# A decoder layer: layer one's attention scores computed by row halves of the array, with a new deal of PSUM banks

## The diff under test

In layer one the contraction of a score matmul is packed in half of the array's rows. Each half (partitions 0 to 63 and 64 to 127) holds three slots of 16 rows for two of the four heads, and four rows more for the maxima. A group's scores for one block of queries and keys are then two matmuls of half the columns, one on each half of the rows, each into a bank of its own. The rows used are 48 (52 with the maxima) of each half where they were 96 (104) of the whole. The mask's matmuls stay at all 128 rows: four of 256 columns in place of two of 512.

The banks are dealt anew for both layers: banks 0 and 1 for the second part of the maxima, banks 4 and 5 for the large part of the exponential (1024 columns, now first), and banks 2 and 3 for both small parts, columns 0 to 255 of each read by VectorE and 256 to 511 by ScalarE. ScalarE's second exponential waits until VectorE has read its part of the shared banks. TensorE begins a step's scores once both exponentials of the group before are read, makes all scores, then all masks, and then the items that stood between the two parts. The weights of q and k are put in the new row order by 12 copies of ScalarE ahead of TensorE's first matmul, k's padding on GpSimd takes 4 instructions for each batch where it took 8, the stacking of q is 6 transfers for each batch, and some positions in the list of steps move by a step or two.

```diff
+MBANK, SBANK, EBANK = 0, 2, 4
...
-TURN_AT = ((0, 0), (0, 0), (1, 1))
-Q1_AT = (2, 9, 18)
+TURN_AT = ((0, 0), (0, 0), (0, 0))
+Q1_AT = (1, 9, 18)
...
-READY = (0, 5, 14, 15, 29, 38, 40, 39)
+READY = (0, 4, 13, 15, 26, 38, 40, 37)
...
@@ queue of SyncE: stacking of layer one's q
+                if a == 0:
+                    for part, slots in ((high, HI1), (low, LO1)):
+                        if part is low:
+                            sp.wait_ge(*copied(*piece))
+                        for i in slots:
+                            for r in range(0, P, HALF):
+                                sp.dma_start(place[r + SUB * i:r + SUB * i + SUB, :],
+                                             part[r:r + HALF, buf, :, :].rearrange("p c s -> p (c s)").bitcast(F32))\
+                                  .then_inc(s_qst[a][b], 16)
+                    return
...
@@ ScalarE, ahead of its first item
+            act.wait_ge(s_wqkv, 16)
+            for c in range(KC):
+                for r in range(2):
+                    copy(wq_rows[:, c, P * r:P * r + P].rearrange("p (d w) -> p d w", d=D1),
+                         wqkv[:, c, 0:E].rearrange("p (d r w) -> p r d w", d=D1, r=2)[:, r])
+                    for n in range(2):
+                        w = wqkv[:, c, E + n:E + G1 * D1:2].rearrange("p (d r j) -> p r d j", d=D1, r=2)[:, r]
+                        last = copy(wk_rows[:, c, n, HALF * r:HALF * r + HALF].rearrange("p (i d j) -> p i d j", i=4, j=2),
+                                    w[:, None, :, :].to_broadcast([P, 4, D1, 2]))
+            last.then_inc(s_rows, 1)
...
@@ ScalarE, in each step
                 n = line.pass2.get(s)
                 if n is not None:
-                    act.wait_ge(s_p2, 2 * n + 1)
+                    act.wait_ge(s_p2, 2 * n + 2)
                     if n >= 2:
                         act.wait_ge(s_pv, n - 1)
-                    act.activation(probs[:, n % 2, 0, :], ps[:, 3, :], ACT.Exp).then_inc(s_exp, 1)
+                    act.activation(probs[:, n % 2, 0:2, :], ps[:, EBANK:EBANK + 2, :], ACT.Exp).then_inc(s_exp, 1)
                 for it in line.items.get((s, 1), []):
                     copy_item(it)
                 if n is not None:
-                    act.wait_ge(s_p2, 2 * n + 2)
-                    act.activation(probs[:, n % 2, 1:3, :], ps[:, 4:6, :], ACT.Exp).then_inc(s_exp, 1)
+                    if s in line.pass1:
+
+                        act.wait_ge(s_max, 2 * line.pass1[s] + 1)
+                    act.activation(probs[:, n % 2, 2, :].rearrange("p (x c) -> p x c", x=2), ps[:, SBANK:SBANK + 2, S:2 * S],
+                                   ACT.Exp).then_inc(s_exp, 1)
                 before = line.pass2.get(s - 1)
                 if before is not None:
...
@@ VectorE, in each step
+                    def maximum(u, src):
+
+                        if a == 0:
+                            dst = m[:, u, :, g % RUN].rearrange("p (x j) -> p x j", x=2)
+                            src = src.rearrange("p x (j k) -> p x j k", j=2)
+                        else:
+                            dst, src = m[:, u, :, g:TILES:4], src.rearrange("p x (j k) -> p j x k", j=2)
+                        dve.tensor_reduce(dst, src, AX.X, ALU.max, negate=True).then_inc(s_max, 1)
+
                     dve.wait_ge(s_p1, 2 * n + 1)
+                    maximum(0, ps[:, SBANK:SBANK + 2, 0:S])
...
+                    maximum(1, ps[:, MBANK:MBANK + 2, :])
...
@@ TensorE: scores and mask
             def hide(bank, width, cols):
 
-                blk = ps[:, bank, :].rearrange("p (h k) -> p h k", k=width)[:, :, cols]
-                return mm(blk, identb[:, :], mask[:, None, :].to_broadcast([P, 512 // width, P]), False, True)
+                blk = ps[:, bank, 0:2 * width].rearrange("p (h k) -> p h k", k=width)[:, :, cols]
+                return mm(blk, identb[:, :], mask[:, None, :].to_broadcast([P, 2, P]), False, True)
 
             def scores_max(n, part):
 
 
                 a, b, g = GROUPS[n]
-                place = place_of(a, b)
-                q = q_stack[0:SUMS, place, :, :]
-                k = k_heads[0:SUMS, place, :, :]
-                if a == 0:
-                    t = g // RUN
-                    for bank, qb, kb in ([(0, 0, 0)], [(1, 1, 0), (2, 1, 1)])[part]:
-                        last = mm(ps[:, bank, :], q[:, g, P * qb:P * qb + P],
-                                  k[:, HG * t:HG * t + HG, P * kb:P * kb + P], True, qb != kb)
-                    last = hide(2 * part, P, slice(0, P))
-                elif part == 0:
-                    for x in range(2):
-                        last = mm(ps[:, 0, S * x:S * x + S], q[:, g + 4 * x, 0:P],
-                                  k[:, 2 * g + G1 * x:2 * g + G1 * x + 2, 0:P], x == 0, False)
-                    last = hide(0, P, slice(0, P))
-                else:
-                    for x in range(2):
-                        mm(ps[:, 1 + x, :], q[:, g + 4 * x, P:S], k[:, 2 * g + G1 * x:2 * g + G1 * x + 2, :], True, False)
-                        last = hide(1 + x, S, slice(P, S))
+                q, k = q_stack[:, place_of(a, b), :, :], k_heads[:, place_of(a, b), :, :]
+                cols, keys = (slice(0, P), slice(0, P)) if part == 0 else (slice(P, S), slice(0, S))
+                for x in range(2):
+                    bank = SBANK + x if part == 0 else MBANK + x
+                    if a == 0:
+                        rows, tile, heads = slice(HALF * x, HALF * x + PAIRS), g, slice(2 * (g // RUN), 2 * (g // RUN) + 2)
+                    else:
+                        rows, tile, heads = slice(0, SUMS), g + 4 * x, slice(2 * g + G1 * x, 2 * g + G1 * x + 2)
+                    mm(ps[:, bank, 0:S if part == 0 else 2 * S], q[rows, tile, cols], k[rows, heads, keys],
+                              True, False)
+
+            def hide_later(part):
+
+                for x in range(2):
+                    last = hide(SBANK + x, P, slice(0, P)) if part == 0 else hide(MBANK + x, S, slice(P, S))
                 last.then_inc(s_p1, 1)
 
             def scores_exp(n, part):
 
                 a, b, g = GROUPS[n]
-                place = place_of(a, b)
-                rows = slice(0, SUMS + 2 * HPT[a])
-                q = q_stack[rows, place, :, :]
-                k = k_heads[rows, place, :, :]
-                if a == 0:
-                    t = g // RUN
-                    for bank, qb, kb in ([(3, 0, 0)], [(4, 1, 0), (5, 1, 1)])[part]:
-                        last = mm(ps[:, bank, :], k[:, g, P * kb:P * kb + P], q[:, RUN * t:RUN * t + RUN, P * qb:P * qb + P])
-                else:
-                    for x in range(part, part + 1):
+                q, k = q_stack[:, place_of(a, b), :, :], k_heads[:, place_of(a, b), :, :]
+                cols, keys = (slice(P, S), slice(P, S)) if part == 0 else (slice(0, S), slice(0, P))
+                for x in range(2):
+                    bank, at = (SBANK + x, S) if part == 0 else (EBANK + x, 0)
+                    if a == 0:
+                        t, jj, ap = pair_of(g)
+                        rows = slice(HALF * x, HALF * x + PAIRS + HPT[a])
+                        tiles = slice(RUN * t + 2 * ap, RUN * t + 2 * ap + 2)
+                        last = mm(ps[:, bank, at:2 * S], k[rows, 2 * t + jj, keys], q[rows, tiles, cols])
+                    else:
+                        rows, n_cols = slice(0, SUMS + 2 * HPT[a]), (2 * S - at) // 2
                         for j in range(2):
-                            last = mm(ps[:, 3 + x, S * j:S * j + S], k[:, 2 * g + G1 * x + j, 0:P],
-                                      q[:, g + 4 * x, :])
-                    for u in range(HG if part == 1 else 0):
-                        last = mm(ps[:, 5, P * u:P * u + P], k[:, 2 * g + G1 * (u // 2) + u % 2, P:S],
-                                  q[:, g + 4 * (u // 2), P:S])
+                            last = mm(ps[:, bank, at + n_cols * j:at + n_cols * j + n_cols],
+                                      k[rows, 2 * g + G1 * x + j, keys], q[rows, g + 4 * x, cols])
                 last.then_inc(s_p2, 1)
...
@@ TensorE, in each step
+                        pe.wait_ge(s_qst[a][b], stacked(a))
+                        pe.wait_ge(s_pad, pads_until(a, b) - (2 if a == 0 else 0))
                     elif a == 0 and g == RUN:
-                        if b == 0:
-                            pe.wait_ge(s_qst[0][0], 16 * SLOTS * 2)
                         pe.wait_ge(s_pad, pads_until(a, b))
-                    if m >= 1:
-                        pe.wait_ge(s_max, 2 * m - 1)
+                if n is not None and (n,) in order["negmax"]:
+
+                    pe.wait_ge(s_nst[order["negmax"][n,]], neg_stacked(n))
+                if m is not None or n is not None:
+                    if begun[0] >= 1:
+
+                        pe.wait_ge(s_max, 2 * begun[0] - 1)
+                    if begun[1] >= 1:
+                        pe.wait_ge(s_exp, 2 * begun[1])
```

(112 more changed lines are left out.)

68 lines of the change are left out of this document (25 added, 43 removed), and 14 rows, old and new, of the table CHAIN.

## What the kernel has to compute

```python
# x: (4, 256, 256) float32
def layer_one(X, Wq, Wk, Wv, Wo):          # 32 query heads, 8 key/value heads, D = 8
    q = (X @ Wq).reshape(b, s, 32, 8).transpose(0, 2, 1, 3).reshape(b, 4, 8, s, 8)
    k = (X @ Wk).reshape(b, s, 8, 8).transpose(0, 2, 1, 3)
    v = (X @ Wv).reshape(b, s, 8, 8).transpose(0, 2, 1, 3)
    scores = einsum('bagsd,bgtd->bagst', q, k) / sqrt(8)
    probs = softmax(where(causal, scores, -inf), axis=-1)
    return einsum('bagst,bgtd->bagsd', probs, v) ... @ Wo
x = x + layer_one(layernorm(x))
x = x + layer_two(layernorm(x), ctx)       # 16 heads, D = 16, keys and values from ctx, causal
x = x + moe(layernorm(x))                  # 8 experts, top 2, plus a shared expert, width 176
```

## Where the time went without the edit

| | |
|---|---|
| median of 3 runs | 400.65 us (400.56 to 402.13) |
| the profiled execution | 400.92 us, its span 399.2 us |
| PE busy | 361.6 us (91%) |
| PEld (weight load) busy | 258.1 us (65%) |
| DVE busy | 237.0 us (59%) |
| ACT busy | 190.7 us (48%) |
| POOL busy | 182.1 us (46%) |
| chain that ended last, by engine | PE 58%, DVE 16%, issue 13%, POOL 9%, ACT 2%, DMA 1% |

### One profiled run, no edit

How to read it: one execution, slowest core, us unless ns; L and a number is a source line. 1 busy time by engine, 2 the same in 40 slices (tenths; PEclk the granted TensorE clock), 3 DMA queues, 4 the chain that set the end, 5 groups by cost and what they waited for, 6 DMA issues and landing times.

```text
span 399.2 us, 6863 instructions
## 1 busy us (share of the span) xinstructions
PE 361.6 (91%) x2455; PEld 258.1 (65%) x2466; DVE 237.0 (59%) x523; ACT 190.7 (48%) x382; POOL 182.1 (46%) x253
## 2 busy tenths in 40 slices
PE   7789999999989999899689989579999968999995
PEld 7443656565556566476467767356888856888884
DVE  6975565558755875566256765764664564644442
ACT  1211656656555665654124667343444624454441
POOL 3480725554293393555432635423347234344531
PEclk9986999999999999999857999758999989999999
DMA  4635055267305509250540000000000000100001
GB/s 145 191 59 117 8 79 164 65 159 103 89 5 81 82 6 127 36 80 4 81 79 2 4 6 2 0 2 1 1 2 0 2 0 0 55 1 2 0 2 54
DMA packets 9330, 18.87 MB, mean 47 GB/s; under 512 B 1104, under 2 KB 3584, under 8 KB 9296
## 3 DMA queue, kind: packets, MB, share of 16 engines
q1 hardware_dynamic: 8144, 12.37, 18.3%
q10 hardware_dynamic: 1152, 6.05, 4.8%
HBM read 7.50 MB, written 1.05 MB: 21 GB/s over the span
## 4 chain that ended last, share of the span: by engine, by line
PE 58%; DVE 16%; issue 13%; POOL 9%; ACT 2%; DMA 1%; DVEq 0%; POOLq 0%; ACTq 0%
PE ps L1042 36%; PE ps L1048 17%; POOL xn L653 5%; DVE neg_row L946 2%; POOL up_half L632 2%; DVE neg_row L943 2%; PE ps L1114 2%; PE ps L1069 2%; POOL down_half L638 2%; DVE newton L212 1%; DVE newton L213 1%; DVE stats L816 1%; DVE rstd L214 1%; DVE low L898 1%; DVE o_norm L972 1%
## 5 line engine op out<-in xcount | busy, mean ns | idle before, releaser
L622 POOL TENSOR_SCALAR_AFFINE_SELECT probs<-probs 128x512 f32<-128x512 f32 (+1 forms) x112 | 64.5, 590 | 92.5 <-ACT probs L749 73.4
L1048 PE MATMUL ps<-x_half,up_half 128*128 128x512 f32 (+1 forms) x312 | 80.9, 410 | 3.5 <-POOL up_half L632 3.5
L1048 PEld LDWEIGHTS ps<-x_half,up_half 128*128 128x128 f32 (+1 forms) x312 | 58.2, 192 | 18.0 <-issue 3.0
L632 POOL TENSOR_TENSOR up_half<-up_s,up_half 128x512 fp32r<-128x512 f32 (+1 forms) x26 | 33.8, 1299 | 76.4 <-ACT up_half L660 76.4
L1042 PE MATMUL ps<-q_stack,k_heads 104*128 104x512 f32 (+2 forms) x224 | 68.6, 400 | 0.0
L1042 PE MATMUL ps<-k_heads,q_stack 96*128 96x512 f32 (+1 forms) x160 | 64.1, 466 | 2.8 <-DVE neg_row L943 1.5
L749 ACT ACTIVATE probs<-ps 128x1024 f32<-128x1024 f32 x48 | 49.2, 1024 | 35.0 <-PE ps L1042 34.4
L943 DVE TENSOR_REDUCE neg_row<-ps 128x4 f32<-128x1024 f32 x32 | 39.2, 1224 | 31.8 <-PE ps L1042 31.8
L590 POOL TENSOR_SCALAR k_heads<-k_rep,head_mask 104x256 fp32r<-104x256 f32 (+1 forms) x48 | 34.6, 740 | 23.2 <-DVE k_rep L892 21.1
L1048 PE MATMUL ps<-down_half,hid_half 128*128 128x256 f32 (+1 forms) x312 | 44.9, 294 | 0.0
L1042 PE MATMUL ps<-probs,v 128*32 128x256 f32 (+1 forms) x768 | 41.4, 333 | 1.6 <-ACT flat L660 1.0
(11 more groups left out here) (112 smaller groups left out, 496.5 us busy)
## 6 DMA issues: line engine op xcount, KB each, us to landing
q_stack<-high SPq DMA_DIRECT2D x14, 256.0 KB, 4.9
up_s<-in_w_up ACTq DMA_DIRECT2D x4, 792.0 KB, 4.2
k_rep<-high SPq DMA_DIRECT2D x8, 256.0 KB, 5.3
q_stack<-low SPq DMA_DIRECT2D x7, 256.0 KB, 6.0
down<-in_w_down ACTq DMA_DIRECT2D x2, 768.0 KB, 4.9
res<-in_x SPq DMA_DIRECT2D x4, 256.0 KB, 4.7
k_rep<-low SPq DMA_DIRECT2D x4, 256.0 KB, 6.2
out<-res SPq DMA_DIRECT2D x4, 256.0 KB, 2.3
```

Of the source, the lines that this page charges most:

```text
L622: pool.affine_select(out=blk, in_=blk, compare_op=ALU.is_ge, fill=0.0, base=0, pattern=[[0, 512 // width], [1, P]], channel_multiplier=-1)\
L632: pool.tensor_tensor(lo, w, hi, ALU.subtract).then_inc(s_uplo, 1)
L1048: last = pe.matmul(dst, a, b, start=start and k == 0, stop=stop and k == len(todo) - 1, **more)
```

## A guess before measuring

The prediction took TensorE, full in layer one, as the bound. From 400.65 us it took 14 us for layer one's steps, added 1 us for layer two and 3 us for the start: about 391 us, range 382 to 400 us.

## Measured

The kernel now needs 3.9% more time.

The changed kernel takes 417.35 us (median of 4, 415.16 to 418.48) against 401.39 us: slower, ratio 1.039 with a 95% interval of 1.032 to 1.045. Its profiled execution has a span of 413.4 us against 399.2. (Two of the kernels that follow ran slower at a lower clock in half of their runs or more: the one with every pair on the same half of the rows is told by its other two runs, and the old scores in the relaxed order, 406.41 us over all ten runs of which six were such, by the ratio of the other four.)

The account below looks back on a forecast made before the run.

Parts of the forecast that it names:

- TensorE sets the pace in layer one: Layer one, 70 to 110 us: TensorE busy 39.64 of 40 us at full clock, other engines 14 to 22 us spare.
- matmuls on separate halves of the rows overlap: Layer one's six score matmuls per step: side by side they cost half, 0.81 us less, counted as 0.6 us.
- 0.4 to 0.5 us is kept in each of 32 steps of layer one: Layer one: steps with an item go from 4.30 to about 3.8 us, saving about 14 us over some 32 steps.
- the one chain that the prediction priced: Next scores wait for both exponentials; the small one (0.60 us) waits for the item's copy and VectorE's first maximum (0.69 us).
- the forecast 2.9 us: Layer one: a step without an item comes to about 2.9 us by the chain of new waits.
- layer two loses 1 us: Layer two: matmuls no fewer and steps get the same waits, counted as 1 us lost.
- the start costs 3 us: Start: twelve weight copies, the third early transpose and first steps with VectorE idling between maxima cost about 3 us.
- The rival that the prediction named: Shared banks tie engines into one loop: steps keep 4.3 us, layer two's grow, about 405 us; slower given 0.10.

Follow-up runs that it names:

- the old scores in the relaxed order: Kernel before with the new order, but flips, their copies and first masks early, small exponential ahead of other items' copies; wait for both exponentials kept: ratio 1.000.
- the relaxed kernel: Changed kernel with flips, their copies and first masks early, small exponential ahead of other items' copies; row halves, banks, wait for both exponentials kept: 407.18 us.

## Review

### Why the prediction was wrong

It forecast 391 us, faster with a chance of 0.80, and the kernel takes 417.4 us.

- That TensorE sets the pace in layer one, and that matmuls on separate halves of the rows overlap: right. The eight score matmuls of a step take 0.91 us, where the six larger ones before took about 6 x 0.27 = 1.6 us (five matmuls of 512 columns in 1.35 us, from 88.85 to 90.20 us in the kernel before). With every pair put on the same half, so that none overlap, they take 1.58 us and the kernel about 435.5 us. The Trainium skill, "TensorE: Matmul & The Clock Gate", section "The mechanism", has matmuls on different row groups run at once; this trace agrees.
- That 0.4 to 0.5 us is kept in each of 32 steps of layer one, 14 us in all: the step that failed. Between groups 0 and 31 layer one lost 7.1 us. Over the 17 steps from group 0 to 17, all at full clock, 2.7 us was kept, 0.16 us a step, because TensorE waited 7.5 us there, 0.44 us a step, where it had waited 0.2 us in all. The small exponential, the one chain that the prediction priced, makes 3.3 us of that. Overlooked was that the flips (the transposes of results) moved next to the product with the values. Both use one bank, and the flip's copy stands behind ScalarE's 1.02 us exponential: 2.2 us. A step without an item does take the forecast 2.9 us (2.94 from 71.52 to 74.46), but such a step took 3.09 us before (62.41 to 65.50), so 0.15 us was kept in it. In the 14 steps from group 17 to 31 9.8 us was lost, at a mean clock of 0.82 against 1.00.
- That layer two loses 1 us: mis-sized. Its matmuls have the same columns as before, and its 11 steps from group 36 to 47 took 45.0 us against 38.9, 6.1 us more. It pays for the new order without cheaper scores, most of it at the flip's copy: 6.9 us of waits in 8 places where it was 1.0 us in 2. With both chains relaxed the same steps took 41.4 us.
- That the start costs 3 us: mis-sized. Group 0's product with the values begins 6.3 us later. The weight copies are not it: ScalarE is done with them at 6.94 us, and TensorE's first product with the weights begins at 9.82 us against 9.44. The first score matmul begins at 20.90 us against 18.35, the mean clock from 20 to 30 us is 0.50 against 0.84, and up to group 0 TensorE waits 3.9 us for VectorE's maxima against 1.8.
- The clock was not in the sum at all, and by an estimate it is the largest term. TensorE spends 75.2 us at half clock against 48.7. Two executions of the kernel before give a price: 398.76 us at a mean clock of 0.948 and 404.58 us at 0.931 are 5.8 us for 14.3 us more at half clock, 0.41 us for each. Two of the changed kernel, 415.16 us at 0.909 and 418.48 us at 0.900, give the same. By it the 26.5 us more cost about 11 of the 14.2 us between the two spans. The extra half clock lies in the start and between groups 17 and 31; from group 31 to 36 there is less of it (mean clock 0.99 against 0.80), and this stretch became 4.3 us shorter. The price does not hold everywhere: two executions of the relaxed kernel, 406.37 us at 0.926 and 407.45 us at 0.910, differ by 1.1 us for 13.1 us.
- The rival that the prediction named was that the shared banks tie VectorE, ScalarE and TensorE into one loop. Such a loop is what held TensorE back, but it does not need the sharing: with the old banks and the new order the kernel before loses as well, and with the shared banks and a relaxed order the changed one wins back 10.2 us. The rival's 405 us was too low, and a slower kernel had been given a chance of 0.10.

The main cause is the new order of work. Put on the kernel before, with its own scores and banks, it makes 442.0 us of 402.6 with the flips behind other items, and 416.1 us of 401.9 with the flips early. In the changed kernel it holds back TensorE through two chains that cover for each other. With the flips early alone the time stayed at 417.4 us, because the wait for the small exponential rose from 7.5 to 16.8 us. With the small exponential ahead of all the items' copies alone it rose to 428.2 us. With both chains relaxed, and the first masks early, it fell to 407.2 us, row halves, banks and the wait for both exponentials unchanged. The Trainium skill, "TensorEngine Tiling (Array Packing)", section "PSUM Bottleneck", says that tiling speeds up the matmuls and not the reading of their results; here TensorE waited for readers whose durations had not changed (1024, 600 and 693 ns).

TensorE then ran at half clock more, and what it had to do took 1.8 times as long there. From the timeline of the changed kernel, the scores, masks and flip of a step at full clock (111.25 to 112.61 without the flip) and at half clock (117.41 to 119.81):

```profile
111.25 0.39 PE L1086 MATMUL ps<-q_stack,k_heads 52*128 52x256 f32 x2 [0.48 <-ACT probs L784]
...
112.61 0.38 PE L1157 MATMUL ps<-ident,o_raw 128*128 128x128 f32 x2
...
116.39 1.08 PE L1114 MATMUL ps<-ident,xn 128*128 128x128 f32 x4 [2.13 <-POOL xn L681]
117.41 0.58 PE L1086 MATMUL ps<-q_stack,k_heads 52*128 52x256 f32 x2
...
119.81 0.63 PE L1157 MATMUL ps<-ident,o_raw 128*128 128x128 f32 x2
```

Scores and masks took 1.36 us and then 2.40 us. That the clock is part of the loss is supported by the kernel with the product with the values made twice: about 38 us more work, 23.6 us less at half clock, and only 7.7 us more time. That the new waits are what brings the clock down is argued and not shown: at 116 us it fell behind a wait for GpSimd that the kernel before has too.

What stays open is the last 5 us, and why the cheaper scores are worth so little. In the same relaxed order the kernel with row halves has a ratio of 1.014 and the one with the old scores 1.000, and their profiled spans are 405.2 and 401.5 us. The start is more than the whole of that difference: the row halves reach group 0 at 48.9 us against 44.2, with about 24.4 against 10.6 us at half clock, and take 356.3 us from there against 357.3. What in the start costs it (the order of the first score steps, the earlier transposes, the wait for all of the first stacked q) no run separated. Nor was it separated whether the lighter work of TensorE lowers its clock from group 0 to 31 (about 17.4 us at half clock against 3.9).

### What to carry to other kernels

When work is taken off the engine that sets the pace, look next at the chains that its order had kept apart: which neighbours share a bank, and what the engine that frees the bank does first. Two chains that end at nearly the same time have to be relaxed together, since undoing one of them can show nothing. Price the new waits for every stage, also for those that get the order without the saving. And price TensorE's clock along with its work: in this kernel what was won at full clock was lost again at half clock.

### What was not expected of the hardware

- The clock fell behind a wait of 2.13 us and not behind one of 1.90 us. In the changed kernel TensorE was busy for 1.57 of the 4.00 us up to 116.40, where the longer wait ends (the row at 116.39), and from 116 to 128 us the mean clock was 0.50. In the kernel before it was busy for 2.02 of the 4.00 us up to 112.50, where the shorter one ends at the same point of the program, and the clock stayed at 1.00. This is one pair of traces and no rule. The Trainium skill, "TensorE: Matmul & The Clock Gate", section "HAM oscillation — how this bites in real kernels", has idle gaps bring the clock down; this trace agrees in kind, with the gap of 2.13 us.
- Adding work cost little: about 38 us more matmuls for 7.7 us more time.
- Two executions of one kernel, the one before, differ by 5.8 us with the mean clock, 0.948 and 0.931.
